# A ViT tower's routed mixture, late tokens and spectrum: one spreading product, an earlier up product, mixed modes turned on chip, and half of the low parts on VectorE

### Which function is being tuned?

```python
# routing of the experts
token_repr = x.mean(axis=1)
probs = jax.nn.softmax(token_repr @ router_w.T, axis=-1)          # 11 partitions of 6
topk_vals, topk_idx = jax.lax.top_k(probs, TOP_K)
topk_vals = topk_vals / topk_vals.sum(axis=-1, keepdims=True)
expert_weights = jnp.einsum('bk,bke->be', topk_vals, pw[topk_idx])
expert_weights = jnp.where(expert_weights > 1e-06, expert_weights, 0.0)
h = jax.nn.gelu(jnp.einsum('bsd,edf->ebsf', x, W1) + b1[:, None, None, :], approximate=False)
out_e = jnp.einsum('ebsf,efd->ebsd', h, W2) + b2[:, None, None, :]
return jnp.einsum('be,ebsd->bsd', expert_weights, out_e)
...
# spectral layer: 64 modes, each with its own 128x128 complex matrix
q_ft = jnp.fft.rfft(q, axis=1)
w = weights_real[:, :, :modes] + 1j * weights_imag[:, :, :modes]
out_modes = jnp.einsum('bmd,dem->bme', q_ft[:, :modes, :], w)
out_ft = jnp.zeros((Bq, n_freq, Dq), dtype=out_modes.dtype).at[:, :modes, :].set(out_modes)
out = jnp.fft.irfft(out_ft, n=Lq, axis=1)
```

### Which lines change?

It has four parts.

1. Routing: six small products with the table of partition weights become one product of the constant 1/128 matrix with a widened tile (11 x 6 x batch), formed by VectorE (for the first batch by GpSimd) and scaled by 128 at the copy. For the first batch the product and its copy stand behind chunk (0, 2), GpSimd's routing work behind the scan stage, and the split of the first x at state 10 and 11 in place of 14 and 15.
2. The up product of chunk (0, 0) stands in front of the last read-out's sums, in another PSUM bank (3), and waits for the last scan alone.
3. `mix` and `finish` become one block. The 64 modes go in 8 parts; VectorE and ScalarE take turns to copy a part from PSUM, TensorE transposes it, they copy it into a tile with the modes last, and when all are there TensorE transposes 8 images' tiles back into the layout that the round trip to DRAM gave.
4. Of the 12 low parts of the late patches, chunks 1, 3 and 5 of pairs 2 and 3 are VectorE's, in `dve_step`, behind the read-out of the same step.

```diff
-LATE_POOL = {(0, 4): [("normalize", 1, 0)], (0, 6): [("low", 2, 0)], (0, 8): [("low", 2, 1)], (0, 9): [("low", 2, 2)],
-             (0, 10): [("low", 2, 3)], (0, 11): [("low", 2, 4)], (0, 12): [("low", 2, 5)], (0, 14): [("x", 1, 0)],
+LATE_POOL = {(0, 4): [("normalize", 1, 0)], (0, 6): [("low", 2, 0)], (0, 9): [("low", 2, 2)],
+             (0, 11): [("low", 2, 4)], (0, 14): [("x", 1, 0)],
              (1, 5): [("low", 3, 0)],
-             (1, 6): [("normalize", 2, 0), ("low", 3, 1)], (1, 8): [("low", 3, 2)], (1, 9): [("low", 3, 3)],
-             (1, 10): [("low", 3, 4)], (1, 11): [("low", 3, 5)], (2, 1): [("x", 2, 0)],
+             (1, 6): [("normalize", 2, 0)], (1, 8): [("low", 3, 2)],
+             (1, 10): [("low", 3, 4)], (2, 1): [("x", 2, 0)],
              (2, 6): [("normalize", 3, 0)], (2, 14): [("x", 3, 0)]}
+LATE_DVE = {(0, 8): (2, 1), (0, 10): (2, 3), (0, 12): (2, 5), (1, 7): (3, 1), (1, 9): (3, 3), (1, 11): (3, 5)}
...
-            sp.wait_ge(T_.low.sem, T_.low.at(n - 1))
+            sp.wait_ge(T_.even.sem, T_.even.at(n - 1))
+            sp.wait_ge(T_.odd.sem, T_.odd.at(n - 1))
...
-        nc.gpsimd.tensor_tensor(pl[:, c], pix[:, c], ph[:, c], ALU.subtract).then_inc(T_.low.sem, 1)
+        nc.gpsimd.tensor_tensor(pl[:, c], pix[:, c], ph[:, c], ALU.subtract).then_inc(T_.even.sem, 1)
+    def dve_step(dve, u, k):
+        if (u, k) in LATE_DVE:
+            n, c = LATE_DVE[u, k]
+            dve.wait_ge(T_.high.sem, T_.high.at(n, c + 1))
+            dve.wait_ge(T_.tok.sem, T_.tok.at(n - 1, c + 1))
+            nc.vector.tensor_tensor(pl[:, c], pix[:, c], ph[:, c], ALU.subtract).then_inc(T_.odd.sem, 1)
...
-ROUTE_PE, ROUTE_ACT, ROUTE_DVE, ROUTE_POOL = (1, 11, 14), (5, 12, 15), (3, 7, 8, 9, 10), (6, 7, 8)
+ROUTE_PE, ROUTE_ACT, ROUTE_DVE, ROUTE_POOL = (1, 11), (5, 12), (3, 7, 8, 9, 10), (6, 7, 8)
+ROUTE_WIDEN = 13
+ROUTE_LATE = (0, 2)
 SPLIT_W1_ACT, SPLIT_W1_POOL = ((6, 1), (6, 2), (6, 4), (6, 14)), ((6, 5), (6, 6), (6, 8), (7, 2))
-SPLIT_X = 14
+SPLIT_X = 10
...
-        return M.ps[:, (0, 3, 1, 2)[u % UPS], 0:T]
+        return M.ps[:, (3, 0, 1, 2)[u % UPS], 0:T]
...
+    def by_expert(b, chosen):
+        B = rows(b)[1]
+        shape = [NPART, EXP, B]
+        weights = S.pw[:].rearrange("q (e d) -> q e d", e=EXP)[:, :, 0:1].to_broadcast(shape)
+        return weights, chosen.unsqueeze(1).to_broadcast(shape)
...
-            for e in range(EXP):
-                mm = nc.tensor.matmul(spread_of(b)[:, e], S.pw[:, e * D:(e + 1) * D], selt[:, 0:B],
-                                      start=True, stop=True)
-            mm.then_inc(r.spread.sem, 1)
+            nc.tensor.matmul(spread_of(b), S.mean[0:NPART], wide[:, :, 0:B], start=True, stop=True)\
+                .then_inc(r.spread.sem, 1)
...
-            nc.scalar.activation(S.ew[:, :, a:a + B], spread_of(0), ACT.Copy).then_inc(r.ready.sem, 1)
+            nc.scalar.activation(S.ew[:, :, a:a + B], spread_of(0), ACT.Copy, scale=float(D)).then_inc(r.ready.sem, 1)
...
+        if part == 5:
+            pool.wait_ge(r.taken.sem, r.taken.at(0))
+            weights, chosen = by_expert(0, selt[:, 0:B])
+            v.tensor_tensor(wide[:, :, 0:B], weights, chosen, ALU.mult).then_inc(r.copied.sem, 1)
...
-            pe.wait_ge(M.s.ys.sem, M.s.ys.at(S.G - 1))
+            pe.wait_ge(M.s.st.sem, M.s.st.at(S.G - 1))
+        elif (n, i) == (0, 1):
+            pe.wait_ge(M.s.hc.sem, M.s.hc.at(S.G - 1))
...
-        up(pe, n, i)
+        if (n, i) != (0, 0):
+            up(pe, n, i)
...
+                    if not ahead and k == NS - 1:
+                        E.up(pe, 0, 0)
...
+                elif at == ROUTE_LATE:
+                    E.route_pe(pe, 0, 2)
...
+                if at == ROUTE_LATE:
+                    E.route_first_act(act, 2)
...
-                        if k == NS - 1:
-                            for part in ROUTE_POOL:
-                                E.route_first_pool(pool, part)
+                        if k == ROUTE_WIDEN:
+                            E.route_first_pool(pool, 5)
...
+            for part in ROUTE_POOL:
+                E.route_first_pool(pool, part)
...
-def mix(nc, S):
...
-            eng.dma_start(by_mode[:, k * each:(k + 1) * each], rows[:, k * each:(k + 1) * each]).then_inc(moved, 16)
...
-            eng.dma_start(S.O[c * MODES:(c + 1) * MODES], S.by_mode[:, c * B:(c + 1) * B]).then_inc(S.mixed, 16)
...
+def mix_and_finish(nc, S, I, out):
...
+        def mix_at(k):
+            at = k // MIX_BANKS * EACH * D
+            return mx_ps[:, k % MIX_BANKS, at:at + EACH * D]
+        def rows_part(eng_copy, k):
+            return eng_copy(rows[:, k], mix_at(k))
+        def wide_part(eng_copy, k):
+            given = t_ps[:, k % 2, 0:EACH * D].rearrange("q (m r) -> q r m", r=STRIP)[:, 0:ROWS]
+            to = wide[:, :, :, k * MS:(k + 1) * MS].rearrange("q b c m -> q c b m")
+            return eng_copy(to, given.rearrange("q (c b) m -> q c b m", c=2))
+        def o_pair(eng_copy, n):
+            return eng_copy(S.O[:, n * PAIR:(n + 1) * PAIR].rearrange("q b e -> q (b e)"), mx_ps[:, n, 0:PAIR * D])
+        def dve_copy(to, given):
+            return nc.vector.tensor_copy(to, given)
+        def act_copy(to, given):
+            return nc.scalar.activation(to, given, ACT.Copy)
...
+            def mix(k):
+                if k >= MIX_BANKS:
+                    pe.wait_ge(rows_act if k % 2 else rows_dve, (k - MIX_BANKS) // 2 + 1)
+                to = mix_at(k)
+                for j in range(EACH):
+                    for c in range(2):
+                        for strip in range(STRIPS):
+                            m = STRIPS * (EACH * k + j) + strip
+                            at = m * 3 * B + (1 - c) * B
+                            mm = nc.tensor.matmul(
+                                to[strip * STRIP:(strip + 1) * STRIP, j * D:(j + 1) * D],
+                                S.Q[:, at:at + STRIP], w[:, m, c], start=(c == 0), stop=(c == 1),
+                                skip_group_check=True, tile_position=(0, strip * STRIP))
+                mm.then_inc(mixed, 1)
+            def turn(k):
+                pe.wait_ge(rows_act if k % 2 else rows_dve, k // 2 + 1)
+                if k > 1:
+                    pe.wait_ge(wide_act if k % 2 else wide_dve, k // 2)
+                for j in range(EACH):
+                    mm = nc.tensor.transpose(t_ps[:, k % 2, j * D:(j + 1) * D], rows[:, k, j * D:(j + 1) * D],
+                                             S.ident[:])
+                mm.then_inc(turned, 1)
+            def turn_back(n):
+                for b in range(PAIR):
+                    mm = nc.tensor.transpose(mx_ps[:, n, b * D:(b + 1) * D],
+                                             wide[:, n * PAIR + b].rearrange("q c m -> q (c m)"), S.ident[:])
+                mm.then_inc(back, 1)
...
+                if n % 2:
+                    pe.wait_ge(o_act, n // 2 + 1)
+                else:
+                    pe.wait_ge(o_dve, n // 2 + 1)
...
-            pe.wait_ge(S.mixed, 32)
+            mix(0)
+            for k in range(1, PARTS):
+                mix(k)
+                turn(k - 1)
+            turn(PARTS - 1)
+            pe.wait_ge(wide_dve, PARTS // 2)
+            pe.wait_ge(wide_act, PARTS // 2)
+            for n in range(G):
+                turn_back(n)
...
-            act.preload_act_table_set(LOG_EXP)
...
+            odd_rows(1)
+            for k in range(3, PARTS, 2):
+                odd_rows(k)
+                odd_wide(k - 2)
+            odd_wide(PARTS - 1)
+            for n in range(1, G, 2):
+                act.wait_ge(back, n + 1)
+                o_pair(act_copy, n).then_inc(o_act, 1)
...
+            even_rows(0)
+            for k in range(2, PARTS, 2):
+                even_rows(k)
+                even_wide(k - 2)
+            even_wide(PARTS - 2)
+            for n in range(0, G, 2):
+                dve.wait_ge(back, n + 1)
+                o_pair(dve_copy, n).then_inc(o_dve, 1)
```

More of the change, by code:

```diff
@@ L454, in chunk @@
         pe.wait_ge(T_.high.sem, T_.high.at(n, c + 1))
-        pe.wait_ge(T_.low.sem, T_.low.at(n, c + 1))
+        which = T_.odd if c % 2 else T_.even
+        pe.wait_ge(which.sem, which.at(n, c // 2 + 1))
         for j, (w, pixels) in enumerate(((S.tok_wh, ph), (S.tok_wh, pl), (S.tok_wl, ph))):
@@ L592, in pool_step @@
                 finish_x(pool, n)
-    s.load, s.pe_step, s.act_step, s.pool_step = load, pe_step, act_step, pool_step
+    s.load, s.pe_step, s.act_step, s.pool_step, s.dve_step = load, pe_step, act_step, pool_step, dve_step
     return s
@@ L633, in tokens @@
         s = S.tk = signals(S.ctx, nc, "tk", high=CH, low=CH, tok=CH, raw=1, mid=1, sq=1, var=1, log=1, rec=1, nrm=1, h=1,
-                           cen=1, sq2=1, var2=1, log2=1, rec2=1, x=1)
+                           cen=1, sq2=1, var2=1, log2=1, rec2=1, x=1, even=CH // 2, odd=CH // 2)
+        s.even.base = s.odd.base = -CH
```

(64 more changed lines are left out.)

### What did one profiled run look like?

How to read it: one execution, slowest core, us unless ns; L and a number is a source line. 1 busy time by engine, 2 the same in 40 slices (tenths; PEclk the granted TensorE clock), 3 DMA queues, 4 the chain that set the end, 5 groups by cost and what they waited for, 6 DMA issues and landing times. The chain is left out here.

```text
span 581.8 us, 6579 instructions; the slowest of 8 cores (577.5 to 581.8 us)
## 1 busy us (share of the span) xinstructions
PE 506.2 (87%) x2000; PEld 289.2 (50%) x2000; DVE 441.7 (76%) x533; ACT 392.8 (68%) x676; POOL 310.8 (53%) x222
## 2 busy tenths in 40 slices
PE   7897979989998889899889998888579999999835
PEld 4543534545554344454444444443246777776833
DVE  3538889898988999999999999999982624534413
ACT  3455884796787769589778769797256677746404
POOL 0205599489974976886884898698413001000002
PEclk8997999999998999999999999999989999999968
DMA  8519062115506104300600600510006910000031
GB/s 225 148 43 250 1 168 64 76 52 125 196 0 169 56 1 124 101 0 26 200 0 24 201 1 4 167 73 1 1 1 198 317 64 0 1 1 0 19 93 55
DMA packets 13987, 47.21 MB, mean 81 GB/s; under 512 B 1703, under 2 KB 5868, under 8 KB 13440
## 3 DMA queue, kind: packets, MB, share of 16 engines
q1 hardware_dynamic: 12382, 45.38, 26.5%
q10 hardware_dynamic: 1570, 1.41, 0.8%
HBM read 44.73 MB, written 2.06 MB: 80 GB/s over the span
## 5 line engine op out<-in xcount | busy, mean ns | idle before, releaser
L1828 POOL TENSOR_TENSOR mb_rings<-scan 128x788 f32<-128x788 f32 x127 | 226.1, 1800 | 42.9 <-DVE mb_rings L1921 25.7
L1921 DVE TENSOR_TENSOR_SCAN mb_rings<-mb_ps,mb_rings 128x788 f32<-128x788 f32 x106 | 189.9, 1791 | 14.1 <-ACT mb_ps L1643 7.7
L1465 PE MATMUL mb_ps<-mb_rings,ident 128*128 128x394 f32 x512 | 194.5, 502 | 5.7 <-ACT mb_ps L1673 5.7
L1643 ACT ACTIVATE mb_ps<-scan,neg_a 128x394 f32<-128x394 f32 x212 | 116.9, 583 | 73.2 <-DVE mb_rings L1921 70.4
L1932 DVE TENSOR_TENSOR mb_rings<-mb_rings,mb_ps 128x788 f32<-128x788 f32 x128 | 121.5, 950 | 8.6 <-PE mb_ps L1456 3.9
L1465 PEld LDWEIGHTS mb_ps<-mb_rings,ident 128*128 128x128 f32 x512 | 95.9, 194 | 59.1 <-issue 12.5
L1456 PE MATMUL mb_ps<-mb_bc,sel 96*128 96x394 bf16 x128 | 43.5, 339 | 40.3 <-DVE mb_rings L1932 40.1
L1456 PEld LDWEIGHTS mb_ps<-mb_bc,sel 96*128 96x128 bf16 x128 | 12.4, 97 | 92.2 <-DVE mb_rings L1932 82.7
L1921 DVE TENSOR_TENSOR_SCAN mb_rings<-scan,mb_rings 128x788 f32<-128x788 f32 x22 | 52.4, 2381 | 0.5 <-POOL mb_rings L1828 0.5
L1229 PE MATMUL mb_conv_ps<-mb_rings,mw 128*128 128x394 f32 x128 | 51.8, 493 | 0.0
L1247 ACT ACTIVATE mb_rings<-mb_ps,cols 128x394 f32<-128x394 f32 x64 | 35.8, 591 | 20.0 <-PE mb_ps L1194 19.9
(11 more groups left out here) (316 smaller groups left out, 757.0 us busy)
## 6 DMA issues: line engine op xcount, KB each, us to landing
scan<-b_rows SPq DMA_DIRECT2D x31, 788.0 KB, 6.8
scan<-in_modes_w SPq DMA_DIRECT2D x4, 2048.0 KB
late_pix<-in_pixels SPq DMA_DIRECT2D x2, 1176.0 KB, 9.8
mw<-in_moe_w SPq DMA_DIRECT2D x2, 1024.0 KB
tk_pix<-in_pixels SPq DMA_DIRECT2D x2, 588.0 KB, 10.6
out<-fi_res SPq DMA_DIRECT2D x4, 197.0 KB, 3.4
tk_pix<-in_pixels SPq DMA_DIRECT2D x2, 392.0 KB, 8.1
scan<-b_rows SPq DMA_DIRECT2D x1, 591.0 KB, 4.0
```

Source lines behind the costliest of these rows:

```text
L1465: mm = nc.tensor.matmul(y_ps[:, half, 0:T], S.ident[:], hc[:, k % RING, half], start=False, stop=(k == NS - 1), skip_group_check=(n + d > 0))
L1643: return nc.scalar.activation(out, dt[:, d, half], ACT.Exp, scale=S.neg_a[:, d, half, k:k + 1])
L1828: nc.gpsimd.tensor_tensor(db[:, k % RING], dtx[:, d], bs[:, k].unsqueeze(1).to_broadcast([P, 2, T]), ALU.mult).then_inc(s.db.sem, 1)
L1921: nc.vector.tensor_tensor_scan(hst[:, k % RING].rearrange("q h t -> q (h t)"), decays.place(S, (n, d, k)), db[:, k % RING].rearrange("q h ...
```

### How fast was the old version?

| what | before |
|---|---|
| time, median of 3 (us) | 584.12 (583.74 to 584.53) |
| the profiled execution's own time (us) | 583.64 |
| its span, slowest core (us) | 581.8 (cores 577.5 to 581.8) |
| granted clock of the cores | 0.973 to 0.980 |
| PE busy (us, share) | 506.2 (87%) |
| DVE busy | 441.7 (76%) |
| ACT busy | 392.8 (68%) |
| POOL busy | 310.8 (53%) |

### What happened to the run time?

The edit saved 1.7% of the run time.

The changed kernel takes 574.45 us (median of 4, 572.12 to 575.52) against 584.33 us for the kernel before in the same session; the ratio is 0.9826, 95% interval 0.9808 to 0.9843, which is 9.2 to 11.2 us less.

A forecast was written before the change was run, and what follows sets the result against it. The prediction saw four places with four limits, among them the DRAM round trip and a busy TensorE; gains 5.6 + 2.4 + 1.6 + 0.5 = 10.1 us gave 574.0 us, in 8 of 10 cases 571.0 to 578.0.

The forecast's parts named there:

- end 5.6: Last stage: on-chip turn replaces the DRAM round trip, saving 4.6 us, plus about 1 us from warm back transforms.
- experts' stage 2.4: Experts' stage: six spreading products of 1.50 us become one of about 0.3; two batches there save 2.4 us.
- hand-over 1.6: Scan to experts: small products and GpSimd's split out of the way, one up product early; third up product 1.6 us earlier.
- low parts 0.5: Units 0 and 1: six subtractions move from GpSimd to VectorE, which waited for GpSimd; gain counted as only 0.5 us.
- 3.0 us was assumed: Behind the last mode product: copies and transposes up to the back transform, with hand-overs, take 3 us instead of 9.35.
- about 1.7 us lie inside the products: Last stage: 16 transposes between the mode products, 0.11 us apart, add about 1.7 us.
- The clock was under-priced: Last stage: back transforms ran at a low granted clock after the idle gap; warm, about 1 us less.
- TensorE, busy 89.4 of 90 us: Experts' stage: TensorE is busy nearly throughout, so the work it sheds counts as time saved.
- 0.55 us each, 3.3 us: Units 0 and 1: cost to VectorE of the six subtractions it takes on from GpSimd.
- The waits for GpSimd, 6.6 us: Units 0 and 1: VectorE waited 6.6 us for GpSimd, which sheds six subtractions of 1.01 us.
- over 90% busy: Units 0 and 1: VectorE's claimed load, the reason for counting only 0.5 us of gain.
- The strongest way to slower: Last stage: 8 parts wait out copies, tail 3 us over the round trip; subtractions lengthen scan 3 us: 586 us; slower 0.04.

### Why was the prediction right: the total and each part's sign held, with three sizes off?

The forecast was 574.0 us (571.0 to 578.0), the sum of four gains: end 5.6, experts' stage 2.4, hand-over 1.6, low parts 0.5. Measured: 574.45 us against 584.33 us. The main cause, and the largest share, is the new end, about half of the gain: with the old end alone put back, the changed kernel took 578.23 us, and its ratio to the kernel before rose from 0.983 to 0.992; with the new end alone, the kernel before gave up 4.5 us of its last two stretches. That the total came within 0.5 us is in part luck: the end was priced 1.1 us too high and the hand-over 1.0 us too low.

- **The end, forecast 5.6 us, was 4.5 us (medians).** The kernel before waits for the mixed modes' round trip through DRAM, 9.35 us on the slowest core, the one that I read; the changed one needs 2.5 us there, where 3.0 us was assumed. The term that was too small is that of the 16 transposes between the mode products, "about 1.7 us lie inside the products": the products' stretch grew by 3.06 us, 7.22 to 10.28. I had priced a transpose at 0.11 us, its spacing in a row of transposes. Here they come in pairs between groups of products; a pair takes 0.37 us, the six pairs that lie inside 2.2 us, and each group of 32 products takes 1.01 us instead of 7.22 / 8 = 0.90, another 0.8 us. The slowest core was also not a typical one: from the first mode product to the first back transform it took 16.6 us; the median of the cores was 15.5, and a DMA's landing varies by core (15.0 to 16.6) where the new stretch is 12.8 on every one. The clock was under-priced: about 1 us was forecast for back transforms that no longer run at 1.2 GHz behind an idle gap, and the last stretch fell from 13.4 to 11.6 us, 1.8 us (1.2 us on the slowest core). In the kernel before it is 12.8 us long on the core with 2.9 us of half clock behind its first back transform and 13.75 us on the one with 4.9 us, with the others in line between them: half a us for each.
- **Two spreading products in the experts' stage, forecast 2.4 us, were 2.2 us.** At full clock each took 0.39 to 0.40 us in place of 1.50, where about 0.3 was forecast, and what lies between the two and behind them kept its 42.6 and 27.1 us. That TensorE, busy 89.4 of 90 us, sets this stage was right: cutting the one product into six again made the stretch from the last gate (VectorE's multiplication that closes the scan stage) to the first mode product 108.6 us long instead of 105.5, for three batches.
- **The hand-over, forecast 1.6 us, was 2.6 us** to the start of the third up product. From the last but one read-out to the last gate 0.65 us was gained and from there to the third up product 0.93 us more (1.96 to 1.03), together the forecast's 1.6. What it missed is 1.0 us before that (46.26 to 45.28 us from the gate of unit 6, the last but one, to the last but one read-out), in the routing's tiny VectorE operations: one of them fell from 1.10 to 0.14 us, a second from 0.92 to 0.22, and a third, now beside GpSimd's moved split of x, rose from 0.22 to 0.92. The early up product has little part in the gain: with it put back behind the sums the kernel took 573.71 us, the changed kernel 574.45 and 573.18, and the stretches say 0.13 us net.
- **The low parts, forecast 0.5 us, are 0.5 us in unit 1 and unresolved in unit 0**, with both terms mis-sized, so that the size came out by luck. With all 12 low parts back on GpSimd unit 1 took 50.6 us again, not 50.1. The six subtractions were to cost VectorE 0.55 us each, 3.3 us; they cost 0.55, 1.22, 1.59, 1.62, 1.15 and 1.40 us, 7.5 us. The waits for GpSimd, 6.6 us, went to nothing, where I had counted on far less. VectorE was also not "over 90% busy" there before, but busy 30.2 of 35 and 44.6 of 50 us, 86 and 89%.
- **Not foreseen: the clock at 0.81** in the experts' stage, 2.4 us by the stretches (107.9 against 105.5). It was there in one of two profiles of the changed kernel, and in none of four kernels that differ from it in one part each, so the change does not bring it as a rule; whether it makes it more frequent, so few profiles do not tell. What sets it off was not found out. The Trainium skill, TensorE: Matmul & The Clock Gate, Part 1, tells of a peak-current limiter that takes a whole die to 13/16 of the clock once three of its cores run dense matmuls. The level, 0.81, agrees; that it comes with every such load does not: all eight cores are as dense in the profiles without it. Nor did it take a die as one: it lasted 15.1 us on cores 0 to 3, 13.9 us on cores 4 and 5 and 10.3 us on cores 6 and 7. The low clock is also why the first profile alone would have mis-told the gain of the routing products.

The strongest way to slower, each of the 8 parts waiting out its copies, did not happen: between two groups of products there is only the pair of transposes, and TensorE was busy through all 10.24 us of that stretch.

The missed 1.0 us and the costly subtractions can be read in the timelines. In the kernel before, whose timeline comes first, a sum of 2 numbers on VectorE and GpSimd's multiply end together:

```profile
419.04 1.72 POOL L1828 TENSOR_TENSOR mb_rings<-scan 128x788 f32<-128x788 f32 x1 [2.44 <-DVE mb_rings L1921]
419.68 1.09 DVE L1132 TENSOR_TENSOR ex_rt_sc<-ex_rt_sc 2x1 f32<-2x1 f32 x1
```

In the changed kernel that operation takes 0.14 us, since GpSimd is idle there; GpSimd waits for ScalarE's rounding of x, which moved to this place:

```profile
418.91 0.14 DVE L1155 TENSOR_TENSOR ex_rt_sc<-ex_rt_sc 2x1 f32<-2x1 f32 x1
...
419.78 0.92 DVE L1159 SCALAR_TENSOR_TENSOR ex_rt_sel<-ex_rt_two,ex_rt_sc,ex_rt_eq 2x11 f32<-2x11 f32 x1
...
419.80 0.88 POOL L1198 TENSOR_TENSOR mb_xl<-X,mb_xh 128x394 fp32r<-128x394 f32 x1 [7.62 <-ACT mb_xh L1193]
```

Two of VectorE's subtractions in the changed kernel's timeline, the second beside two of GpSimd's multiplies:

```profile
74.96 0.55 DVE L538 TENSOR_TENSOR late_pl<-late_pix,late_ph 128x392 fp32r<-128x392 f32 x1
...
84.64 3.40 POOL L1862 TENSOR_TENSOR mb_rings<-scan 128x788 f32<-128x788 f32 x2
...
86.88 1.59 DVE L538 TENSOR_TENSOR late_pl<-late_pix,late_ph 128x392 fp32r<-128x392 f32 x1
```

GpSimd's pair ends at 88.04, the subtraction begun at 86.88 ends at 88.47, 0.43 us later: it stood still until GpSimd was done. The one at 74.96 met no GpSimd operation and took 0.55 us. The Trainium skill, SBUF — State Buffer, section "SBUF: two separate sides", says that a VectorE operation with two SBUF inputs and a GpSimd operation that reads SBUF exclude each other for a whole instruction; these rows agree. That this made the 1.0 us is argued from the timelines; no run moved the split of x alone.

### What carries over to other kernels?

A round trip through DRAM between two short stages costs its wait and then, through the clock, part of what follows; transposes that interrupt other products cost over twice their spacing in a row (3.06 us for 12 here, 0.26 each against 0.11), so price them in the order in which they will run. Before VectorE takes over an elementwise operation of two SBUF operands from GpSimd, look at what GpSimd runs at that moment: VectorE pays the rest of that operation on top. Compare a stage by stretches on all cores and in more than one profile, and read the granted clock of the stretch first, before a lost gain is laid to the code.

### What did the runs show of the hardware that was not expected?

- A granted clock of 0.81, for 10.3 to 15.1 us, on all eight cores of one execution during dense products, and absent from that stage in the seven other profiles. It took 2.4 us of a 105.5 us stretch. In the profile of the kernel before with the new end alone it came in the scan stage, for about 150 us, on cores 0, 1, 6 and 7 and not on 2 to 5: pairs of cores, not a die.
- A VectorE operation on 2 numbers took 1.09 us beside a GpSimd multiply and 0.14 us without. GpSimd too waits: one of its subtractions, 1.01 us as a rule, took 2.44 us beside a VectorE scan with both operands in SBUF, as the changed kernel's timeline has it:

```profile
75.44 1.79 DVE L1956 TENSOR_TENSOR_SCAN mb_rings<-scan,mb_rings 128x788 f32<-128x788 f32 x1
...
75.59 2.44 POOL L530 TENSOR_TENSOR late_pl<-late_pix,late_ph 128x392 fp32r<-128x392 f32 x1 [1.01 <-ACT late_ph L524]
```

- A pair of 128x128 f32 transposes between groups of mode products takes 0.37 us, where four in a row follow each other every 0.11 us.
